# Two stores moved into the middle of the loads, and the last two loads moved onto the same queue, in a memory-bound 1x1 grouped convolution with GELU

**Trace summary.** How to read it: one execution, slowest core, us unless ns; L and a number is a source line. 1 busy time by engine, 2 the same in 40 slices (tenths; PEclk the granted TensorE clock), 3 DMA queues, 4 the chain that set the end, 5 groups by cost and what they waited for, 6 DMA issues and landing times.

```text
span 203.4 us, 1188 instructions; the slowest of 8 cores (199.6 to 203.4 us)
## 1 busy us (share of the span) xinstructions
PE 130.8 (64%) x256; PEld 40.4 (20%) x256; DVE 88.6 (44%) x128; ACT 68.5 (34%) x65; POOL 0.2 (0%) x4
## 2 busy tenths in 40 slices
PE   0679999999999999999999999529950000000000
PEld 0222222222222222222222222113310000000000
DVE  0126666666767676767676767404650000000000
ACT  0040345454545454545455555642450000000000
POOL 0000000000000000000000000000000000000000
PEclk9999999999999999999999999976997555555555
DMA  5999999999999999999999999999999999999992
GB/s 131 277 324 324 341 331 331 338 345 346 351 326 367 321 352 336 346 336 394 382 349 356 348 237 249 370 338 384 375 358 348 346 352 353 350 350 360 350 365 87
DMA packets 6342, 67.24 MB, mean 331 GB/s; under 512 B 704, under 2 KB 704, under 8 KB 960
## 3 DMA queue, kind: packets, MB, share of 16 engines
q1 hardware_dynamic: 6048, 64.03, 92.5%
q10 hardware_dynamic: 288, 3.15, 4.7%
HBM read 33.62 MB, written 33.55 MB: 330 GB/s over the span
## 4 chain that ended last, share of the span: by engine, by line
PE 57%; DMA 14%; issue 3%; DVE 1%; ACT 1%; SPq 0%; DVEq 0%; ACTq 0%
PE products L138 53%; DMA places<-x 14%; PE parked L138 4%; DVE places L149 1%; ACT places L162 1%; SPq L119 0%; DVEq L147 0%; ACTq L160 0%
## 5 line engine op out<-in xcount | busy, mean ns | idle before, releaser
L138 PE MATMUL products<-places,weights_head 128*128 128x512 f32 x240 | 119.9, 623 | 11.1 <-DMA places<-x 6.2
L149 DVE TENSOR_TENSOR places<-products,places 128x512 f32<-128x512 f32 x120 | 83.0, 692 | 47.8 <-PE products L138 47.8
L162 ACT ACTIVATE places<-places 128x1024 f32<-128x1024 f32 x60 | 63.4, 1057 | 72.4 <-DVE places L149 72.4
L138 PEld LDWEIGHTS products<-places,weights_head 128*128 128x128 f32 x240 | 36.8, 192 | 94.1 <-issue 94.1
L138 PE MATMUL parked<-places,weights_head 128*128 128x512 f32 x12 | 7.3, 740 | 1.7 <-DMA places<-x 1.5
L138 PE MATMUL products<-weights_head 128*128 128x512 f32 x4 | 3.8, 1094 | 6.8 <-DMA weights_head<-wc_head 6.8
L149 DVE TENSOR_TENSOR parked<-parked,places 128x512 f32<-128x512 f32 x6 | 4.2, 700 | 4.8 <-PE parked L138 4.8
L149 DVE TENSOR_TENSOR weights_head<-products,weights_head 128x512 f32<-128x512 f32 x2 | 1.4, 691 | 10.0 <-PE products L138 10.0
L162 ACT ACT_TABLE_LOAD x1 | 1.3, 1283 | 11.5 <-DVE weights_head L149 11.5
L138 PEld LDWEIGHTS parked<-places,weights_head 128*128 128x128 f32 x12 | 2.4, 233 | 7.3 <-issue 7.2
L162 ACT ACTIVATE places<-parked 128x1024 f32<-128x1024 f32 x3 | 2.8, 1015 | 0.0
## 6 DMA issues: line engine op xcount, KB each, us to landing
out<-places SPq DMA_DIRECT2D x21, 1536.0 KB, 51.3
places<-x SPq DMA_DIRECT2D x19, 1536.0 KB, 47.1
places<-x ACTq DMA_DIRECT2D x2, 1536.0 KB, 18.0
weights_head<-wc_head SPq DMA_DIRECT2D x1, 576.0 KB, 5.6
out<-weights_head SPq DMA_DIRECT2D x1, 512.0 KB, 45.7
```

The source lines that it names most:

```text
L138: nc.tensor.matmul(product(u, n, first), weights, cells(u, first, BANK), start=True, stop=True).then_inc(product_ready, 1)
L149: nc.vector.tensor_tensor(total, product(u, n, first), cells(u, first, BANK), ADD).then_inc(sum_ready, 1)
L162: nc.scalar.activation(result(u, first, PIECE), source, GELU).then_inc(gelu_ready, 1)
```

**Starting point.**

| what | value |
|---|---|
| time, median of 3 runs (lowest to highest) | 204.87 us (204.34 to 205.16) |
| time of the profiled execution | 204.97 us |
| span of its slowest core | 203.4 us (cores: 199.6 to 203.4) |
| moved by that core | 67.24 MB, HBM read 33.62 MB, written 33.55 MB |
| SyncE's queue q1 | 64.03 MB, 92.5% of 16 engines' span |
| ScalarE's queue q10 | 3.15 MB, 4.7% |
| PE busy / DVE busy / ACT busy | 130.8 us / 88.6 us / 68.5 us |

**Reference program.**

```python
def _L0_conv_ref(x, wc):                     # wc: (4, 128, 128)
    B, C, H, W = x.shape
    xr = jnp.transpose(x, (0, 2, 3, 1)).reshape(B, H, W, CB, CD)
    out = jnp.einsum('bhwij,ijk->bhwik', xr, wc)
    out = out.reshape(B, H, W, C).transpose(0, 3, 1, 2)
    return jax.nn.gelu(x + out, approximate=False)
```

**Patch.** The loads of units 19 and 20 leave ScalarE's queue and become the last loads on SyncE's, each behind a wait for the store whose place it takes. The stores of units 1 and 2 are issued behind the load of unit 11 instead of behind all loads of SyncE. All other stores follow in the old order. The final waits are for the same semaphores in another order. Arithmetic, tiles and sizes are unchanged.

```diff
--- before.py
+++ after.py
@@ -25,6 +25,8 @@
 PLACES = 18
 PARKED = 0
 SPARE = PLACES
+EARLY = (1, 2)
+EARLY_BEHIND = 11
 REFILL = {19: 1, 20: 2}
 UNPARK = 3
 PLACE = {u: u for u in range(PLACES)}
@@ -33,8 +35,7 @@
 HEAD_TILE = -1
 COMPUTED = [HEAD_TILE] + list(range(UNITS))
 ACTIVATED = [HEAD_TILE] + list(range(1, SPARE + 1)) + [PARKED] + list(range(SPARE + 1, UNITS))
-STORED = [1, 2, 3, HEAD_TILE] + list(range(4, SPARE + 1)) + [PARKED] + list(range(SPARE + 1, UNITS))
-REFILL_BEHIND = {16: 19, 17: 20}
+LATE = [3, HEAD_TILE] + list(range(4, SPARE + 1)) + [PARKED] + list(range(SPARE + 1, UNITS))
 
 BANK = 512
 PIECE = 2 * BANK
@@ -116,15 +117,27 @@
 
         @block.sync
         def _(sp):
+            def load(u):
+                sp.dma_start(cells(u, 0, WIDE), in_dram(u)).then_inc(loaded[u], DMA)
+
+            def store(u):
+                sp.wait_ge(gelu_ready, gelus_through(u))
+                sp.dma_start(out_dram(u), result(u, 0, width(u))).then_inc(stored[u], DMA)
+
             sp.dma_start(weights_head[:, :], wc_head).then_inc(loaded[HEAD_TILE], DMA)
             for u in range(PLACES):
-                sp.dma_start(cells(u, 0, WIDE), in_dram(u)).then_inc(loaded[u], DMA)
+                load(u)
+                if u == EARLY_BEHIND:
+                    for early in EARLY:
+                        store(early)
             sp.wait_ge(sum_ready, sums_through(PARKED))
-            sp.dma_start(cells(SPARE, 0, WIDE), in_dram(SPARE)).then_inc(loaded[SPARE], DMA)
-            for u in STORED:
-                sp.wait_ge(gelu_ready, gelus_through(u))
-                sp.dma_start(out_dram(u), result(u, 0, width(u))).then_inc(stored[u], DMA)
-            for u in STORED:
+            load(SPARE)
+            for u, early in REFILL.items():
+                sp.wait_ge(stored[early], DMA)
+                load(u)
+            for u in LATE:
+                store(u)
+            for u in COMPUTED:
                 sp.wait_ge(stored[u], DMA)
 
         @block.tensor
@@ -160,10 +173,6 @@
                     act.wait_ge(sum_ready, before + (first + PIECE) // BANK)
                     source = parked[:, first:first + PIECE] if u == PARKED else cells(u, first, PIECE)
                     nc.scalar.activation(result(u, first, PIECE), source, GELU).then_inc(gelu_ready, 1)
-                if u in REFILL_BEHIND:
-                    late = REFILL_BEHIND[u]
-                    act.wait_ge(stored[REFILL[late]], DMA)
-                    act.dma_start(cells(late, 0, WIDE), in_dram(late)).then_inc(loaded[late], DMA)
 
     return nc
```

**Forecast.** The prediction took the kernel as bound by its DMA engines. It put 2 us at stake in the slow stretch, gave 0.5 us back for the new turn, expected 1.5 us less: 203.4 us, 8 times in 10 between 201.8 and 205.5.

**Effect.** The kernel needs nearly the same time, 0.48% more.

The changed kernel took 205.61 us (median of 17 runs, 205.0 to 207.08), the kernel before beside it 204.69 us (17 runs, 204.34 to 205.67): ratio 1.0048, 95% interval 1.0033 to 1.0064. It is slower by 0.9 us. Forecast were 203.4 us, and faster.

A forecast was written before the change was run, and what follows sets the result against it.

The forecast's parts named there:

- what binds: Whole kernel: the DMA engines bind; 67.24 MB at about 340 GB/s fill the span, and the change can alter only the rate.
- the slow stretch: The 30 us where ScalarE's two loads shared engines with stores: 325 GB/s; at some 349 about 28 us, so 2 us at stake.
- no new gap: SyncE's queue: it issues far ahead, still holding about seven loads when it waits for early GELUs, so DMA never runs dry.
- an earlier end of TensorE that is worth nothing: TensorE, with refills landing near 110 and 114 us, ends near 142 us instead of 150; off the path, no gain.
- SyncE's waits for the two early stores: On SyncE, the waits on the early stores end near 62 and 67 us with six loads still queued.
- the cause given to those 2 us: Around ScalarE's two loads: two queues mixing loads and stores slow the rate; on one queue that mixing goes, saving 2 us.
- the term for the new turn: Among the loads: a write stretch of about 9 us adds one more turn from reading to writing and back, costing 0.5 us.
- The other side: Loads in the middle: each turn costs, not two queues; mixed rate for 20 us, about 206 us; chance of over 0.5% slower 0.15.

**Why the prediction was wrong.**

**The main cause.** The kernel moves 67.24 MB per core on DMA engines that are busy throughout, and it pays for each time its stream goes from writing back to reading. With all loads ahead of all stores, and so no such turn, it took 202.23 us. The kernel before has one turn, made by two loads on ScalarE's queue that come in among the stores: 204.21 us beside it, so 2.0 us. The change has one turn as well, but as a hand-over within SyncE's queue; the same hand-over, left in its old late place, took 205.02 us, so 2.8 us. The difference is the measured slowdown (both one-queue kernels have ratio 1.0048 to before). Moving the turn into the middle of the loads did nothing by itself.

**Right: what binds, and how large the slow stretch is.** The forecast said that rate alone decides, and that the 30 us at 325 GB/s around ScalarE's two loads hide 2 us. The kernel without a turn gained 2.0 us. That the size fits is in part luck: by the mean of the eight cores' spans (median over the runs) it gained 1.3 us, 199.8 against 201.1, and the rest is that the cores of the kernel before ended further apart.

**Right: no new gap, and an earlier end of TensorE that is worth nothing.** TensorE, forecast to end near 142 us, ended at 142.7 us, about 8 us earlier than before, and the time rose. SyncE's waits for the two early stores, forecast to end near 62 and 67 us, ended at 70.9 and 75.4 us, which cost nothing, since loads were still queued and the DMA share stayed near 1.00.

**Wrong: the cause given to those 2 us.** The forecast put the slow stretch down to two queues sharing the engines, and let it vanish with the second queue. It was the price of the way back from writes to reads, and the second queue made it smaller. The profile of before held a sign of this in a view by queue. Its slowest core from 117 to 124 us, then from 124 to 143 us (packets, MB; q1 is SyncE's queue, q10 ScalarE's):

```profile
DMA packets 148, 1.62 MB, mean 232 GB/s; under 512 B 16, under 2 KB 16, under 8 KB 16
q1 hardware_dynamic: 148, 1.62, 101.2%
...
DMA packets 608, 6.66 MB, mean 351 GB/s; under 512 B 66, under 2 KB 66, under 8 KB 66
q10 hardware_dynamic: 288, 3.15, 49.9%
q1 hardware_dynamic: 320, 3.51, 49.3%
```

The slow 7 us, at 232 GB/s, held stores alone on this core, for the loads on SyncE's queue were long done. No packet of its ScalarE queue had started yet, though its first load was issued at 118.5 us. When the two queues then did share the engines, half and half, they ran at 351 GB/s. The slow stretch was the last writes ahead of the reads, and the forecast's 30 us window had averaged it with the sharing behind it.

Runs confirm that the second queue is not what costs. Putting the same two loads on one queue at about the old time made the kernel 0.48% slower; putting the changed kernel's early stores on a second queue brought it back to the time of before (ratio 0.999, 0.9968 to 1.0013). The Trainium skill's page "DMA: Bandwidth & Descriptors", section "Rules for kernel authors", says that spreading transfers over issuing engines doesn't help bandwidth, since all run on the same 16 engines. For transfers of one direction no run here tests it; at a change of direction the measurement decides, and the second queue was worth 0.5%.

**Wrong: the term for the new turn.** For the write stretch among the loads, with its turn back, 0.5 us was set without any working, and it measures 2.8 us. With both terms as measured the sum comes out: 2.0 us saved, 2.8 us paid, 0.8 us slower, against 0.9 us timed. The rows of the changed kernel's slowest core tell nearly the same. Against the slowest core of the kernel without a turn in the same windows (in us; then busy us of each engine, granted TensorE clock, DMA share and, last, GB/s):

```profile
57.00:62.00 5.00, 4.90 (x11) 1.34 (x10) 3.46 (x5) 3.01 (x3) 0.00 (x0) 1.00 0.98 337
62.00:66.00 4.00, 3.90 (x9) 1.19 (x8) 2.71 (x4) 2.05 (x2) 0.00 (x0) 1.00 0.99 338
66.00:72.00 6.00, 5.85 (x13) 1.78 (x12) 4.03 (x7) 3.04 (x4) 0.00 (x0) 1.00 1.00 334
72.00:76.00 4.00, 3.90 (x9) 1.19 (x8) 2.68 (x5) 2.03 (x3) 0.00 (x0) 1.00 1.02 356
76.00:90.00 14.00, 13.65 (x28) 4.16 (x28) 9.39 (x15) 7.11 (x8) 0.00 (x0) 1.00 0.99 333
```

the changed kernel moved 344, 412, 180, 341 and 320 GB/s. That is 0.33 MB more up to 66 us, (344 - 337) x 5 + (412 - 338) x 4 in KB, and 1.17 MB less after, (334 - 180) x 6 + (356 - 341) x 4 + (333 - 320) x 14. The net 0.84 MB take 2.4 us at 350 GB/s.

**The other side was named but priced too low in chance.** The forecast gave the case "each change of direction costs, not the two queues" about 206 us, and the chance of a slowdown over 0.5% only 0.15. That is what happened, at 205.6 us. In wide windows the profile of before can't tell the two readings apart, for its only turn stands beside its only stretch with two queues. The view by queue above speaks against the sharing, so the turn deserved the better chance.

**Not bytes, and not the missing work.** The changed kernel with its two early stores apart, two turns with one unit of writes each, took 207.88 us, 5.65 us over the kernel without a turn: twice 2.8 us for the same bytes. The kernel without a turn also left out the computation of two units; the changed kernel without that computation kept a ratio of 1.0036 (1.0012 to 1.006).

**What stays open.** Why a turn costs what it does, why it is the last writes that are slow, and why a second queue makes it cheaper. The DMA share stayed near 1.00 while the rate fell to 180 GB/s, so packets took longer and the engines did not stand idle; whether that is the memory behind them or the engines themselves, no run here separates. In the changed kernel all eight cores had the low stretch at the same time, 66 to 72 us, at 180 to 209 GB/s; it was not tried with the cores turning at different times. In the kernel before one core had loads moving again from 121 us on, while until 124 us the slowest still moved stores alone, at 215 GB/s from 122 us, so a part played by the other cores' reads isn't ruled out.

**What to carry to other kernels.**

Where the DMA engines are busy throughout, count how often the stream goes from writes back to reads, and spend places in SBUF on making that rarer; here each time cost 2.0 to 2.8 us of 205, on one queue the same for one and for two units of 1.5 MiB. If it can't be avoided, keep it in one block and put the transfers of the minority direction on a second queue. A stretch of low GB/s at full DMA share has more than one reading. Where two features stand side by side (two queues, and a change of direction), narrow the window and ask which queue's packets moved in it before charging one of them.

**What the runs showed of the hardware that was not expected.**

- A turn from loads to stores shows a short rise: 412 GB/s from 62 to 66 us in the changed kernel. The kernel without a turn back has such a rise as well, where its stores begin (394 GB/s at 105 to 110 us). In the changed kernel it gives back over a quarter of what is lost behind it (0.33 of 1.17 MB).
- In a hand-over from stores to loads on one queue the low rate is in the last store and not in the loads: 180 GB/s for 6 us, counted by bytes the second of the two early stores, with the DMA share at 1.00. The loads behind it ran at 341 GB/s for 4 us and at 320 instead of 333 for 14 us more. With the turn left in the late place it was again the last store ahead of the loads.
- Stores alone ran at 350 to 354 GB/s on a core (145 to 198 us) in every kernel here. The Trainium skill's page "HBM Reference", section "Specifications (TRN2)", gives about 358 GB/s for each core when both cores of a pair stream; the traces agree, 1 to 2% below it. Loads alone were further below, at 337 and 341 GB/s in the kernel before.
- The slowest core's span alone hides part of the change. In the profiled executions it is 203.4 us before and 203.5 us after, but the mean of the eight spans rose from 201.3 to 202.7 us: before, every second core was done at 199.6 to 200.2 us, after the change none before 201.4 us. The median of many timed runs showed the 0.9 us, the pair of profiled executions (204.97 and 205.0 us) did not. By the mean span the turn on one queue at about the old time cost 1.2 us more than on two (202.2 against 201.1 us, medians over the runs), by the time of the slowest core 0.8 us.
